# Lookups by a digit of 256 values, gathers moved to the sort stage, and TensorE's order in the third pass of a graph network kernel

### Which function is being tuned?

```
# layer 0, 8 heads
e     = leaky(attn_src[src] + attn_dst[dst] + attn_edge)
a_dst = clip(segment_softmax(e, dst), 1e-9)
a_src = clip(segment_softmax(e, src), 1e-9)
msg   = segment_sum(feat_src_fc[src] * sqrt(a_dst * a_src), dst)
# layer 3, 8 heads of 32
x_j   = x_l[src]
alpha = sum(att * leaky(x_r[dst] + x_j)) + log(edge_weight)
out   = segment_sum(x_j * segment_softmax(alpha, dst), dst) + bias
```

### What was edited?

The lookups of 8 values per row use a low digit of 256 values, held as two one-hots of 128 ("ways"), and a high digit of 13. Each part of the table is multiplied once per way into the same PSUM sum. The masked tile is 104 instead of 200 numbers per edge, and one PSUM bank holds 4 edges instead of 2. The node rows of 80 columns for the messages (`GOT0`) are gathered by GpSimd in the sort stage; the messages stage then looks up 4 turns for these values and 18 for the others, and gathers 128 columns. In the third pass TensorE's chain step stands behind the pair's sums instead of ahead of them. The scatter stage gets buffers of its own for two tiles that shared the lookup's.

```diff
-LOOKED = 15 * 2 * RU
+GOT0 = 5 * 2 * RU
+LOOKED = 18 * 2 * RU
...
-        self.w, self.per = w, 8 if w <= 2 else 2
+        self.w, self.ways = w, 1 if w <= 2 else 2
+        self.per, self.nh = 8 if w <= 2 else 4, -(-NT // self.ways)
...
+            for way in range(self.ways):
+                ins = e.tensor_scalar(self.hot[:, s, way, :], self.row[:, s, :], g.iota_p[:, way:way + 1], None,
+                                      ALU.is_equal)
+            ins.then_inc(self.hot_ready[s], 1)
...
                     for part in range(3):
-                        m = e.matmul(o, lhsT=self.hot[:, s, i * P:(i + 1) * P],
-                                     rhs=self.parts[:, part].rearrange("p w c -> p (w c)"),
-                                     start=part == 0, stop=part == 2)
+                        for way in range(self.ways):
+                            m = e.matmul(o, lhsT=self.hot[:, s, way, i * P:(i + 1) * P],
+                                         rhs=self.parts[:, part, way].rearrange("p w c -> p (w c)"),
+                                         start=part == 0 and way == 0, stop=part == 2 and way == self.ways - 1)
...
+                link(e.tensor_single_scalar(di[:, :], g.src_c[:, :], 2 * P - 1, ALU.bitwise_and))
+                link(e.tensor_copy(low8[:, :], di[:, :]))
+                e.sem_inc(low_ready, 1)
+                link(e.tensor_single_scalar(di[:, :], g.src_c[:, :], 8, ALU.arith_shift_right))
+                link(e.tensor_copy(g.s8_c[:, :], di[:, :]))
...
+        ahead = Ahead(g, "bs", GOT0)
...
             @block.gpsimd
             def _(e):
+                ahead.gather(e, [g.src_c[:, AHEAD0:AHEAD0 + GOT0]], g.T0[:, :], got)
                 e.wait_ge(stored, 16)
...
+                link(e.tensor_copy(XP[:, AHEAD0:AHEAD0 + GOT0, :], got[:, :, 8:16]))
...
                 for t in range(0, ET + LAG, 2):
                     a, c, u = t - LAG, t // CH - 1, t % CH // 2
+                    if t < ET:
+                        q, z = t // QUAD, Z[t // 2 % 3]
...
+                        m.then_inc(summed, 2)
                     if 0 <= c < NC:
                         if u == 1:
...
-                    if t < ET:
-                        q, z = t // QUAD, Z[t // 2 % 3]
...
-                        m.then_inc(summed, 2)
                     if 0 <= a < ET:
```

More of the change, by code:

```diff
@@ L103, in _ @@
                    allow_small_or_imprecise_dtypes=True)
-            e.iota(g.iota_p[:, :], [[0, 1]], base=0, channel_multiplier=1,
+            e.iota(g.iota_p[:, :], [[P, 2]], base=0, channel_multiplier=1,
                    allow_small_or_imprecise_dtypes=True)
@@ L424, in __init__ @@
         self.turns, self.first, self.ru = turns, first, ru
-        self.w, self.per = w, 8 if w <= 2 else 2
+        self.w, self.ways = w, 1 if w <= 2 else 2
+        self.per, self.nh = 8 if w <= 2 else 4, -(-NT // self.ways)
         self.banks = self.ru // self.per
-        self.parts = sb(name + "_parts", [P, 3, w, NT], bf16)
+        self.parts = sb(name + "_parts", [P, 3, self.ways, w, self.nh], bf16)
         self.row = sb(name + "_row", [P, 2, self.ru * P], bf16)
         if same is None:
[L430 to L433, removed]
+            self.rest = sb(name + "_rest", [P, self.ways, w, self.nh])
+            self.hot = sb(name + "_hot", [P, 2, self.ways, self.ru * P], bf16)
+            self.high = sb(name + "_high", [P, 2, self.ru, self.nh])
+            self.picked = sb(name + "_picked", [P, self.ru, w, self.nh])
         else:
@@ L452, in split_table @@
     def split_table(self, e, link, table):
[L454 to L459, removed]
+        link(e.memset(self.parts[:, :, self.ways - 1, :, :], 0.0))
+        for way in range(self.ways):
+            t = table[:, way::self.ways, :].rearrange("p c w -> p w c")
+            n = t.shape[2]
+            rest, parts = self.rest[:, way, :, 0:n], [self.parts[:, k, way, :, 0:n] for k in range(3)]
+            link(e.tensor_copy(parts[0], t))
+            link(e.tensor_tensor(rest, t, parts[0], ALU.subtract))
+            link(e.tensor_copy(parts[1], rest))
+            link(e.tensor_tensor(rest, rest, parts[1], ALU.subtract))
+            link(e.tensor_copy(parts[2], rest))
         e.sem_inc(self.split, 1)
@@ L467, in make_hot @@
             e.wait_ge(self.looked[s], k + 1)
-            e.tensor_scalar(self.hot[:, s, :], self.row[:, s, :], g.iota_p[:, 0:1], None, ALU.is_equal)\
-                .then_inc(self.hot_ready[s], 1)
+            for way in range(self.ways):
+                ins = e.tensor_scalar(self.hot[:, s, way, :], self.row[:, s, :], g.iota_p[:, way:way + 1], None,
+                                      ALU.is_equal)
+            ins.then_inc(self.hot_ready[s], 1)
         def make_high(k, s):
             at = bass.ds(k * (2 * self.ru) + (self.first + s * self.ru), self.ru)
-            e.tensor_tensor(self.high[:, s, :, :], bc_mid(g.iota_row[:, 0:NT], self.ru), bc_last(high[:, at], NT),
+            e.tensor_tensor(self.high[:, s, :, :], bc_mid(g.iota_row[:, 0:self.nh], self.ru), bc_last(high[:, at], self.nh),
                             ALU.is_equal).then_inc(self.high_ready[s], 1)
@@ L482, in finish @@
                 t = slice(b * self.per, (b + 1) * self.per)
-                ps = g.ps[s * 4 + b][:, 0:self.per * self.w * NT].rearrange("p (i w c) -> p i w c", w=self.w, c=NT)
-                h = self.high[:, s, t, :][:, :, None, :].to_broadcast([P, self.per, self.w, NT])
+                ps = g.ps[s * 4 + b][:, 0:self.per * self.w * self.nh]\
+                    .rearrange("p (i w c) -> p i w c", w=self.w, c=self.nh)
+                h = self.high[:, s, t, :][:, :, None, :].to_broadcast([P, self.per, self.w, self.nh])
                 ins = e.tensor_tensor(self.picked[:, t, :, :], ps, h, ALU.mult)
@@ L515, in tensor @@
                 for i in range(self.ru):
-                    n = self.w * NT
+                    n = self.w * self.nh
                     o = g.ps[s * 4 + i // self.per][:, (i % self.per) * n:(i % self.per + 1) * n]
                     for part in range(3):
-                        m = e.matmul(o, lhsT=self.hot[:, s, i * P:(i + 1) * P],
-                                     rhs=self.parts[:, part].rearrange("p w c -> p (w c)"),
-                                     start=part == 0, stop=part == 2)
+                        for way in range(self.ways):
+                            m = e.matmul(o, lhsT=self.hot[:, s, way, i * P:(i + 1) * P],
+                                         rhs=self.parts[:, part, way].rearrange("p w c -> p (w c)"),
+                                         start=part == 0 and way == 0, stop=part == 2 and way == self.ways - 1)
                 m.then_inc(self.looked[s], 1)
@@ L547, in stage_count @@
         slo, shi = g.dhi_s, g.shi_c
-        dlo, dhi = U[:, 0:ET], U[:, ET:2 * ET]
+        dlo, dhi, low8 = U[:, 0:ET], U[:, ET:2 * ET], U[:, 2 * ET:3 * ET]
         onehots = sb("onehots", [P, 4 * RU * P], bf16)
@@ L613, in _ @@
                     link(e.tensor_copy(hi[:, :], di[:, :]))
-                    if lo is slo:
-                        e.sem_inc(low_ready, 1)
+                link(e.tensor_single_scalar(di[:, :], g.src_c[:, :], 2 * P - 1, ALU.bitwise_and))
[3 more added lines that the diff above has]
+                link(e.tensor_copy(g.s8_c[:, :], di[:, :]))
                 e.memset(unit[:, :], 1.0)
@@ L673, in _ @@
                 for i in range(4):
-                    e.transpose(g.ps[i][0:TQ, 0:P], slo[:, i * TQ:(i + 1) * TQ], g.ident[:, :]).then_inc(low_turned, 1)
+                    e.transpose(g.ps[i][0:TQ, 0:P], low8[:, i * TQ:(i + 1) * TQ], g.ident[:, :]).then_inc(low_turned, 1)
                 e.wait_ge(zero_ready, 1)
@@ L728, in stage_scatter @@
         look = Lookup(g, sb, "lka", 8, (ET - AHEAD0) // (2 * RU), AHEAD0)
-        row = look.picked[:, :, :, :].rearrange("p i w c -> p (i w c)")[:, 0:RU * P].bitcast(i32)
         spare = g.X[:, :, :].rearrange("p j d -> p (j d)")[:, 8 * ET:]
-        rows = [row, spare[:, 0:RU * P].bitcast(i32)]
+        rows = [sb("row", [P, RU * P], i32)[:, :], spare[:, 0:RU * P].bitcast(i32)]
         oht = spare[:, RU * P:3 * RU * P].rearrange("p (s i f) -> p s i f", s=2, f=P)
-        rlo = look.hot[:, :, :].rearrange("p s f -> p (s f)").bitcast(i32)
-        hhi = look.high
+        rlo = look.hot[:, 0, :, :].rearrange("p s f -> p (s f)").bitcast(i32)
+        hhi = sb("hhi", [P, 2, RU, NT])
         junk = sb("junk", [P, RU * P], bf16)
@@ L827, in _ @@
                 link(e.tensor_copy(E[:, 0:AHEAD0, :], pre[:, :, 0:8]))
-                look.vector(e, g, g.shi_c, E)
+                look.vector(e, g, g.s8_c, E)
                 e.wait_ge(look.masked[1], 2 * look.turns + 1)
@@ L859, in _, with stage_by_src @@
                             .then_inc(answered, 1)
-def stage_by_src(nc, env, T1, T2):
+def stage_by_src(nc, env, T1, T2, got):
     g = env
@@ L996, in _, with stage_messages0 @@
                             .then_inc(answered, 1)
```

(36 more changed lines are left out.)

### What does the profiler show before the change?

How to read it: one execution, slowest core, us unless ns; L and a number is a source line. 1 busy time by engine, 2 the same in 40 slices (tenths; PEclk the granted TensorE clock), 3 DMA queues, 4 the chain that set the end, 5 groups by cost and what they waited for, 6 DMA issues and landing times. The chain is left out here.

```text
span 3719.7 us, 53116 instructions
## 1 busy us (share of the span) xinstructions
PE 2032.2 (55%) x13772; PEld 1686.9 (45%) x13772; DVE 2559.8 (69%) x6806; ACT 936.6 (25%) x2409; POOL 2183.0 (59%) x2149
## 2 busy tenths in 40 slices
PE   5220566650003622842557556555556588888886
PEld 4210566540003520532456554555555456666655
DVE  2973888999486964597556446545546688888886
ACT  2100001000000000100546441000001367777764
POOL 0777577778406764047577764777771555555562
PEclk7555555785556765855778777777778799999997
DMA  3000233220102312044344433433331778888871
GB/s 129 8 7 22 93 100 99 66 49 3 53 19 46 66 25 62 8 157 142 78 106 106 105 91 111 140 104 105 104 104 36 232 244 247 246 244 247 242 235 36
DMA packets 294701, 401.41 MB, mean 108 GB/s; under 512 B 121381, under 2 KB 217997, under 8 KB 293005
## 3 DMA queue, kind: packets, MB, share of 16 engines
q1 hardware_dynamic: 201208, 215.32, 18.8%
q0 software_dynamic: 87456, 170.60, 17.7%
q10 hardware_dynamic: 5861, 13.54, 1.0%
HBM read 369.23 MB, written 35.15 MB: 109 GB/s over the span
## 5 line engine op out<-in xcount | busy, mean ns | idle before, releaser
L1610 DVE TENSOR_TENSOR acc<-acc,ps 128x256 f32 x832 | 351.0, 422 | 416.8 <-PE ps L1654 406.3
L1872 POOL DMA_INDIRECT G<-XLD,src_t_sb x400 | 379.6, 949 | 289.4 <-PE ps L2182 195.6
L748 POOL DMA_INDIRECT RECD<-REC,rank_c x416 | 458.2, 1101 | 149.4 <-issue 126.5
L1517 POOL DMA_INDIRECT a_G<-H2D,src_t_sb x416 | 403.8, 971 | 187.0 <-issue 126.5
L1654 PE MATMUL ps<-a_OH,a_G 128*128 128x128 f32 x1664 | 298.8, 363 | 211.1 <-DMA a_G<-H2D,src_t_sb 204.4
L1654 PEld LDWEIGHTS ps<-a_OH,a_G 128*128 128x128 f32 x1664 | 289.3, 275 | 220.7 <-issue 211.8
L1517 POOL DMA_INDIRECT ring<-WHD,dsts_t x320 | 304.1, 950 | 123.3 <-issue 94.2
L1654 PE MATMUL ps<-HT,ring 128*128 128x128 f32 x1408 | 243.4, 349 | 208.6 <-ACT ring L1554 200.8
L1654 PEld LDWEIGHTS ps<-HT,ring 128*128 128x128 f32 x1408 | 231.9, 258 | 220.0 <-issue 132.0
L1554 ACT ACTIVATE ring<-ring,a_W 128x128 f32<-128x128 f32 x704 | 209.6, 387 | 249.4 <-DMA ring<-WHD,dsts_t 173.4
L846 PE MATMUL ps<-win_d,X 128*128 128x25 f32 x832 | 187.5, 389 | 139.3 <-DVE X L798 139.3
(11 more groups left out here) (437 smaller groups left out, 4805.6 us busy)
## 6 DMA issues: line engine op xcount, KB each, us to landing
f_XR<-XRD SPq DMA_DIRECT2D x416, 192.0 KB
f_rowb<-LRD SPq DMA_DIRECT2D x104, 256.0 KB, 4.2
sc_lka_picked<-in_src_row_dram SPq DMA_DIRECT2D x26, 512.0 KB
X<-in_src_row_dram SPq DMA_DIRECT2D x26, 512.0 KB
HT<-DLOW SPq DMA_DIRECT2D x26, 512.0 KB
sc_lka_row<-SLOW SPq DMA_DIRECT2D x34, 256.0 KB
lk_row<-SLOW SPq DMA_DIRECT2D x30, 256.0 KB
RECD<-REC,rank_c POOLq DMA_INDIRECT x416
```

What stands on the lines that cost most here:

```text
L748: e.indirect_dma_start(out=g.RECD[:, :], out_offset=IOA(ap=g.rank_c[:, j:j + 1], axis=0), in_=REC[:, j, :], in_offset=None).then_inc(lande ...
L1517: e.indirect_dma_start(out=G[:, s, i, :], out_offset=None, in_=table, in_offset=IOA(ap=index[:, t:t + 1], axis=0))\
L1610: e.tensor_tensor(w, w, g.ps[i % BANKS][:, 0:D].rearrange("p (h n) -> p h n", h=2), ALU.add).then_inc(added, 1)
L1872: e.indirect_dma_start(out=G[:, t % RING, :], out_offset=None, in_=g.XLD[:, :], in_offset=IOA(ap=g.src_t[:, t:t + 1], axis=0))\
```

### How long did it take before?

| | |
|---|---|
| time, median of 3 runs | 3720.03 us (3714.38 to 3726.64) |
| profiled execution | 3721.54 us, span 3719.7 us |
| VectorE (DVE) busy | 2559.8 us (69%) |
| GpSimd (POOL) busy | 2183.0 us (59%) |
| TensorE (PE) busy | 2032.2 us (55%) |
| ScalarE (ACT) busy | 936.6 us (25%) |

### Did it help?

The kernel now needs 2.6% less time.

| | before | after |
|---|---|---|
| time, median of 4 runs | 3719.17 us | 3623.82 us (3622.51 to 3627.2) |
| span of the profiled execution | 3719.7 us | 3620.8 us |
| VectorE (DVE) busy | 2559.8 us | 2449.2 us |
| GpSimd (POOL) busy | 2183.0 us | 2262.5 us |
| TensorE (PE) busy | 2032.2 us | 2014.8 us |

The ratio of the times is 0.9743 (95% interval 0.9725 to 0.9761): faster by 2.6%. The time lies in the range that was given, 6 us above the predicted one.

The account below looks back on a forecast made before the run. It took GpSimd's gathers to bound the messages stage and TensorE's waits for VectorE's chain the third pass. 3720 - 60 (messages) - 55 (third pass) + 13 (sort stage, digits) = 3618 us, range 3580 to 3658.

Parts of the forecast that it names:

- Third pass: TensorE waits 35.7 and 29.4 us for VectorE's chain at the two largest steps; issuing the pair's sums first gains 55 us.
- The rival there: Third pass: later chain answers stall VectorE 2 us at four steps in 26 chunks, 208 us; about 3880 us; slower: 0.03.
- Messages stage: GpSimd's row gathers set the end; moving 48 of 176 away at 1.24 us each gains 60 us, VectorE having 27 us slack.
- The speed of the lookups gives nothing by itself: Messages and scatter stages: GpSimd sets the end and VectorE waits, 27.36 and 51.67 us; shorter scatter lookups counted as nothing.
- Scatter stage: Lookups shorten, but GpSimd's scatter of records ends the stage and VectorE waits 51.67 us for records; nothing counted.
- Sort stage: GpSimd idle 132.19 us; 80 new gathers, slower beside VectorE's scans, overrun by 11 us; extra digit operations add 2 us.
- The sum: Whole kernel: 3720 - 60 - 55 + 13 = 3618 us.

### Why the prediction came out, and which terms were off

The main causes are two. **TensorE's new order in the third pass** alone took 60.4 us off (3657.7 against 3718.1 us). **The faster lookups together with 48 gathers fewer in the messages stage** gave 51 us more: with both, the new order and nothing gathered ahead in the sort stage, the kernel took 3606.5 us. The third piece, 80 columns gathered in the sort stage, cost 17 us, which gives the measured 3623.8 us.

- *Third pass: with the pair's sums issued ahead of the chain step, TensorE's waits for VectorE fill up; 55 us of gain forecast.* The mechanism was right; the gain was 63.9 us. TensorE was busy 636 of 740 us before and 639 of 676.1 us after: its work is unchanged and its idle time went from 104 to 37 us. The size came near in part by luck. The 55 us stood for the waits at two chain steps, 65.1 us, less an allowance for busy neighbours; these two gave 46.5 us, and two smaller steps that had no price gave another 20.7 us. What stays is mostly one wait of 12.6 us behind GpSimd's addition of the bias. The neighbours did not hold the rest back: the transfers rose from 226 to 247 GB/s.
- *The rival there, that the chain's later answers stall VectorE by 2 us at each of four steps, 208 us.* It did not happen. By the program's order an answer has the rest of the pair's round before VectorE asks for it, and among the pass's waits VectorE waits for no answer of the chain; its waits for the sums fell as well, from 66 to 9 us. Its 3880 us come out only if the 55 us are counted as gained besides (3720 + 13 + 208 - 55 = 3886); without them its terms give 3941 us.
- *Messages stage: 48 gathers fewer at 1.24 us, 60 us, with VectorE keeping up.* It gave 56.5 us, and the gathers still ended the stage, by 24 us. The term left out that the gathers slow down beside the new lookups: from first to last issue, one each 1.28 us before (223.4 us for 175 steps) and 1.32 us after (167.5 us for 127). The second comparison with the digit has a part in it: in the kernel with nothing gathered ahead, the 66 gathers that overlap the two comparisons average 1.01 us and the other 62 average 0.94 us; before, the 41 that overlap the one comparison averaged 0.95 us.
- *The speed of the lookups gives nothing by itself.* It holds: with the lookups alone the kernel took 3725.9 us, 8 us more. But without them the moved gathers are worth nothing either: with the old lookups and the same 18 turns it took 3739.8 us, 22 us more, since VectorE became the limit. Neither is the cause by itself; the one makes room for the other.
- *Scatter stage: nothing, since GpSimd's record writes end it.* Right. VectorE's wait for the records grew from 51.7 to 105.6 us, and the sort stage began 2.7 us later than before.
- *Sort stage: the 80 new gathers overrun by 11 us.* This is the step that was mis-sized: the stage grew by 22.5 us, and without the gathers it took 159.1 us, as before (158.7 us). Two parts make the 22.1 us between those two runs. The gathers overrun by 15.6 us: GpSimd's next work begins 138.7 instead of 123.1 us after the stage's start. The other 6.5 us lie in the barrier at the stage's end: from the end of the last gather there to the table store that opens the next stage it takes 11.6 instead of 5.0 us. The prediction shows no working for its 11 us, and it took the 132 us for which GpSimd was idle as room in the stage. Of these, 9.7 us lie ahead of the stage's start (the idle time begins at 978.9 us, the stage at 988.6 us), which leaves 122.5 us. The 80 gathers took 136.3 us, 1.70 us each; 51 of them, beside VectorE's scans and products, took 95 us, 1.86 us each.
- *The sum.* It was near by luck, as terms were off both ways: 9 us too little for the third pass, 12 us too little cost for the sort stage, 3.5 us too much for the messages stage, and 3 us less between the messages stage and the third pass, where nothing was counted. There the barrier behind the messages stage became 4 us shorter, 6.4 instead of 10.5 us.

In this trace a gather by GpSimd slows down when VectorE works on two tensors: 0.95 us alone, 1.65 us beside a scan, 4.40 us beside a product of two tensors of 3328 numbers per partition that itself took 3.63 us. The Trainium skill, GPSIMD Engine Reference, section Specifications, says that GpSimd's SBUF interfaces are shared with VectorE and contended by its instructions with two SBUF inputs; the trace agrees, with those three durations. Two tensors are not the only case: beside the maximum of one tensor with a number, which took 1.89 us, a gather took 2.66 us. And VectorE can be the one that is held up: its operation on 3 numbers took 13.17 us beside GpSimd's addition of 13.69 us.

Not settled: why the barrier behind the sort stage takes 6.5 us more, and most of the 8 us that the lookups alone cost.

### What carries over to other kernels?

Before an engine's loop is made faster, ask which engine ends that stage; speed off the limit is worth what work it lets you move to it, and both edits have to be judged together. An engine that is idle for 132 us has not 132 us to give: count only the part on the work's own side of the barrier, price the work at its duration beside what runs there, and compare with leaving it to the engine that has slack. In a pipelined stream, issue what is ready ahead of what waits for another engine's answer.

### What did the runs show that was not expected?

- The 80 gathers moved into an idle stretch were a loss: 22 us there against 5 us that they save in the messages stage.
- The barriers' lengths go with the number of gathers ahead of them in the stage, but not evenly. Behind the sort stage it is 5.0 us in five kernels with 25 gathers and 11.6 us with 80 + 25, although the last 25 issues are the same. Behind the messages stage it is 10.3 to 10.5 us in three kernels with 176 + 25 gathers and 6.4 us in three with 128 + 25. The cause stays open. The messages stage's last gather and the next stage's first load, before and then after:

```profile
1446.60 0.95 POOL L1021 DMA_INDIRECT MSG<-MSD,end_d  x1 [0.30 <-issue]
...
1458.03 0.32 SPq L1107 DMA_DIRECT2D u_Wa<-in_L_gnn_W_agg_dram  x1
```

```profile
1415.36 0.94 POOL L1035 DMA_INDIRECT MSG<-MSD,end_d  x1 [0.30 <-issue]
...
1422.71 0.32 SPq L1122 DMA_DIRECT2D u_Wa<-in_L_gnn_W_agg_dram  x1
```

- Twice as many products of half the width cost TensorE about the same: 24 of 200 columns took 2.23 us before, 48 of 104 columns 2.37 us after, both at a granted clock of 1.00:

```profile
1190.62 2.23 PE L519 MATMUL ps<-lkx_parts,lk_hot 128*128 128x200 bf16 x24 [0.55 <-DVE lk_hot L468]
```

```profile
1273.74 2.37 PE L529 MATMUL ps<-lk_parts,lk_hot 128*128 128x104 bf16 x48 [0.52 <-DVE lk_hot L475]
```
